# A vision transformer block on one core: image tiles 3 and 4 issued earlier, folded weights copied earlier

**Profiler page.** How to read it: one execution, slowest core, us unless ns; L and a number is a source line. 1 busy time by engine, 2 the same in 40 slices (tenths; PEclk the granted TensorE clock), 3 DMA queues, 4 the chain that set the end, 5 groups by cost and what they waited for, 6 DMA issues and landing times. The chain is left out here.

```text
span 226.1 us, 5724 instructions
## 1 busy us (share of the span) xinstructions
PE 210.4 (93%) x2301; PEld 191.7 (85%) x2301; DVE 149.7 (66%) x379; ACT 117.9 (52%) x252; POOL 32.4 (14%) x34
## 2 busy tenths in 40 slices
PE   7998899892998999999999999999999999799994
PEld 3776899772888889999999999999999988689894
DVE  1003575871869877877787778777877877866634
ACT  2000306751155881598159715971596398277670
POOL 9001022192002001200120012001200100101000
PEclk9999999996799999999999999999999999999999
DMA  6999802935351131332230023002300122010001
GB/s 176 362 165 390 366 16 40 352 78 111 96 103 63 38 31 44 97 94 22 72 35 3 3 71 36 2 3 77 29 3 3 38 49 23 0 38 3 3 35 52
DMA packets 35226, 18.20 MB, mean 80 GB/s; under 512 B 27776, under 2 KB 32768, under 8 KB 35072
## 3 DMA queue, kind: packets, MB, share of 16 engines
q1 hardware_dynamic: 34832, 17.77, 29.3%
q10 hardware_dynamic: 368, 0.07, 0.2%
HBM read 14.56 MB, written 3.27 MB: 79 GB/s over the span
## 5 line engine op out<-in xcount | busy, mean ns | idle before, releaser
L1072 POOL TENSOR_TENSOR rstd<-ve,mhalf 128x2 f32<-128x2 f32 (+1 forms) x18 | 12.6, 701 | 176.2 <-DVE ve L820 176.2
L268 PE MATMUL d<-wf,x_s 128*128 128x192 f32 x168 | 30.3, 331 | 1.6 <-DVE wf L892 1.6
L666 ACT ACTIVATE xs<-xn 128x384 fp32r<-128x384 f32 (+1 forms) x18 | 9.1, 505 | 41.1 <-DVE xn L826 41.1
L268 PEld LDWEIGHTS d<-wf,x_s 128*128 128x128 f32 x168 | 27.0, 190 | 2.9 <-DVE wf L892 2.0
L924 DVE TENSOR_TENSOR gl_lo<-pinv_s,gl_hi 128x512 fp32r<-128x512 f32 (+1 forms) x26 | 17.7, 681 | 17.5 <-ACT gl_hi L682 17.5
L268 PE MATMUL d<-xT,win_hi 128*128 128x256 f32 x138 | 26.2, 286 | 0.0
L268 PE MATMUL d<-w_s,gl_hi 128*128 128x384 f32 x90 | 21.4, 353 | 0.1
L268 PEld LDWEIGHTS d<-xT,win_hi 128*128 128x128 f32 x138 | 20.1, 188 | 1.3 <-ACT xT L662 0.3
L867 DVE TENSOR_SCALAR kbd<-kT,mask_s 96x544 f32<-96x544 f32 x48 | 20.3, 490 | 0.7 <-ACT kT L640 0.7
L268 PE MATMUL d<-xT,wqkv_hi 128*96 128x256 f32 (+1 forms) x90 | 19.3, 294 | 1.0 <-ACT xT L662 1.0
L678 ACT ACTIVATE pinv_s<-d,bin_s 128x256 f32<-128x256 f32 x46 | 19.0, 464 | 1.1 <-PE d L268 1.0
(11 more groups left out here) (138 smaller groups left out, 434.6 us busy)
## 6 DMA issues: line engine op xcount, KB each, us to landing
x_s<-xt SPq DMA_DIRECT2D x8, 768.0 KB, 6.4
wt_s<-wt SPq DMA_DIRECT2D x8, 288.0 KB, 4.9
v_dram<-wt_s SPq DMA_DIRECT2D x8, 192.0 KB, 3.0
vbd<-v_dram SPq DMA_DIRECT2D x96, 16.0 KB, 2.0
out_p<-wt_s SPq DMA_DIRECT2D x8, 192.0 KB, 1.9
wt_s<-win SPq DMA_DIRECT2D x1, 1152.0 KB, 7.6
pinv_s<-pinvt SPq DMA_DIRECT2D x8, 128.0 KB, 5.2
wqkv_raw<-wqkv SPq DMA_DIRECT2D x1, 864.0 KB, 12.3
```

What stands on the lines that cost most here:

```text
L268: return pe.matmul(out, lhsT, rhs, start=start, stop=stop)
L666: return act.activation(xs[:, at:at + n, 0, :], xn[:, at:at + n, :], ACT.Copy)
L1072: pool.tensor_tensor(rstd[:, ln, at:at + n], ve[:, ln, at:at + n], mhalf[:, 0:n], ALU.pow).then_inc(pool_rstd, 1)
```

**Old kernel.**

- median of 3 runs: 230.28 us
- the profiled execution, its own time: 227.94 us
- its span in the profile: 226.1 us
- TensorE matmul / VectorE / ScalarE busy: 93% / 66% / 52%
- granted TensorE clock, mean; 50 to 57 us; 57 to 62 us: 0.985; 0.67; 0.77
- DMA busy, 37 to 41 us; 41 to 45 us; 45 to 50 us: 0.55; 1.00; 0.38
- VectorE, class token's `xs1` low part (L832): 21.73 to 22.09 us
- VectorE, the four copies to `wf` (L892): 22.00 to 23.54 us
- TensorE, group 1's embedding, second tile (L268): 30.27 to about 32.3 us
- queue: `win` issued; images 3 and 4 issued: 22.06 us; 38.78 to 39.69 us
- queue: class token's 6 placements; late weights issued: 33.41 to 37.17 us; 37.27 to 38.74 us

**Task.**

```python
w = einsum('po,eco->ecp', pinv, proj_weight)                 # fold: 1024 -> 256 pixels
h = einsum('bcipjq,ecpq->bije', x_patches, w) + proj_bias    # embed
h = concatenate([broadcast_to(cls_tok), h], axis=1)          # 17 tokens an image
h = h + attn(layernorm(h), w_qkv, b_qkv, w_out, b_out)       # 12 heads of 16
h = h + gelu(layernorm(h) @ in_weight.T + in_bias) @ out_weight   # 768 hidden
```

**Change tried.** Two blocks move, and nothing is computed otherwise. In the queue's program the loads of images 3 and 4 stand right behind that of `win`, ahead of the class token's value and the late weights. In VectorE's program the four copies of the folded weights stand ahead of the class token's normalisation and of the low part of its split; its statistics stay in front.

```diff
             sp.wait_ge(pe_fold, 4)
             sp.dma_start(win_raw, win).then_inc(win_in, 16)
-
+            load_x(3)
+            load_x(4)
 
             sp.wait_ge(dve_cls_val, 1)
             sp.dma_start(vcls_dram, vcls[:]).then_inc(vcls_stored, 16)
...
             for dst, src in ((wout_s[:], wout), (bin_s[:], bin_), (w2_raw, w2)):
                 sp.dma_start(dst, src).then_inc(late_in, 16)
-            load_x(3)
-            load_x(4)
             place_v(0)
...
             stats(lambda t: hcls, 0, 1)
-            normalise(lambda t: hcls, xn1, 0, 1, ("cls", 0)).then_inc(dve_cls_xn, 1)
-            dve.wait_ge(act_cls_hi, 1)
-            low(xs1, xn1, 1).then_inc(dve_cls_lo, 1)
             for n in range(4):
                 dve.wait_ge(pe_fold, n + 1)
                 dve.tensor_copy(wf[:, n // 2].rearrange("p c e -> p (c e)")[:, (n % 2) * 288:(n % 2 + 1) * 288],
                                 fold_ps[n][:, 0:288]).then_inc(dve_fold, 1)
+            normalise(lambda t: hcls, xn1, 0, 1, ("cls", 0)).then_inc(dve_cls_xn, 1)
+            dve.wait_ge(act_cls_hi, 1)
+            low(xs1, xn1, 1).then_inc(dve_cls_lo, 1)
             dve.wait_ge(act_w, 1)
```

**Outcome.** Run time went down by 1.1%.

The changed kernel took 226.77 us (median of 4 runs, 226.17 to 228.39) against 230.25 us, a ratio of 0.9891 with a 95% interval of 0.9842 to 0.9940. A larger set on another chip put it at 226.70 us (12 runs) against 229.06 us (28 runs of the kernel before): ratio 0.9892, interval 0.9858 to 0.9926. The ratios go by the fast runs and are not quotients of the medians, which lie 3.5 us apart in the first set and 2.4 us in the larger one. By both ratios the gain is 1.1%, about 2.5 us. The forecast was 228.4 us, within 225.5 to 230.4.

What follows compares the result with a forecast made beforehand. Past its start the kernel was taken as bound by the nearly always busy tensor engine. PV was to start near 53.5, 1.9 us earlier, with about that gained at the end: 228.4 us, range 225.5 to 230.4 us.

Steps and rivals of the forecast that it cites:

- the tensor engine's first wait: TensorE's 1.57 us wait for the folded weights' copies before the first embedding; copying first should end them some 0.9 us sooner.
- the second wait: TensorE's 5.05 us wait, until 55.38, for the first group's values before PV; said to absorb the work brought forward up to 50 us.
- The prediction's sum for the whole change: Queue chain to first PV: class value lands 35.4, values' store issued 40.8, lands 45.3; PV near 53.5, 1.9 us earlier.
- the exchange: On the queue: values' store lands 4.5 us after issue without images ahead, but is issued later; class value lands 35.4, not 33.41.
- the 8.3 us from landing to PV: Time from the first group's values' store landing (47.07) to PV starting (55.38) before the change, with twelve placing issues following the store.
- what reaches the end: At the kernel's end: the gain was taken as about PV's whole 1.9 us shift.
- TensorE's clock: Behind the wait ahead of the first PV: nothing counted for the clock, since most of that wait stays.

**Why the prediction was right, and where a step of it was wrong.**

**The main cause of the gain is the copies of the folded weights, moved ahead of the class token's norm.** With the copies moved alone the kernel took 226.73 us against 229.06 (ratio 0.9917, 95% interval 0.9885 to 0.9949), and both parts together 226.70 us (0.9892, 0.9858 to 0.9926). With the two image loads moved alone it took 227.69 us (0.9954, 0.9919 to 0.9990). Side by side on that chip the copies alone are 0.95 us faster than the loads alone, by the means, with about 0.7 us either way. What the loads add on top of the copies was not resolved: the medians with and without them differ by 0.03 us.

**Right: the tensor engine's first wait.** The prediction said that copying first brings the first embedding forward by 0.9 us. The idle time ahead of it fell from 1.57 and 1.43 us in the two traces of before to 0.55 us in every trace with the copies moved, also when the fold of the weights, which comes ahead of the copies, ended 1.1 us later.

**Wrong: that the second wait absorbs it.** The prediction said that the 0.9 us are lost in TensorE's 5 us wait ahead of the first PV, the product of the softmaxed scores and the values. But that wait ends when a chain of the DMA queue ends, and that chain starts with the store of the class token's value, which comes earlier with the first embedding. With the copies alone that store was issued 0.5 to 0.7 us earlier, counted from the end of the fold, the first group's values landed 0.8 to 1.0 us earlier, and the kernel gained 0.8%. A wait absorbs a gain only if what ends the wait does not move with it.

**Half right: the loads.** The prediction's sum for the whole change had the class value's store land at 35.4 us, the values' store issued at 40.8 and landed at 45.3; the trace shows 35.62, 40.98 and 45.33. That these agree within about 0.2 us is in part luck: the fold ended 0.35 us earlier in this trace than before, and counted from its end the class value landed 0.6 us later than the sum had it and the values 0.4 to 1.0 us later, over two traces. The prediction named the exchange correctly: image 4 ahead of the class value's store makes it land in 4.2 us instead of 1.5 and every issue behind it later, while the values' store lands in 4.3 to 4.9 us instead of 7.1 to 7.2. What it did not see is that the two nearly cancel. With the loads alone the values' store was issued 2.3 to 2.4 us later behind the fold and landed only 0.05 to 0.3 us earlier. The 1.9 us of the sum (45.3 and the 8.3 us from landing to PV are 53.6, so 1.8 us) held 0.8 us that came from the copies: it let image 4 be issued behind an embedding that ends at 31.5 instead of 32.3. So the sum carried through the second wait what its words said that wait absorbs, and about 1 us was left for the loads, where 0.05 to 0.3 us was measured at the values' landing.

The traces show that image 4, 768 KB, issued just ahead of the class value's store adds 4.17 - 1.53 = 2.64 us to it. The Trainium skill, "DMA: Bandwidth & Descriptors", section "Anatomy of one DMA — SWDGE (gpsimd) path", gives a fit for transfers that GpSimd issues: about 2 us fixed and the bytes at 436 GB/s. These are issued by SyncE's queue; at that rate the 768 KB would take an estimated 1.8 us. The trace does not agree with the rate alone, and the measurement decides.

That this delay is image 4's was shown by moving it alone behind the values: the class value's store landed in 1.53 us again, the values landed 3.4 to 4.0 us earlier behind the fold than with the change, and PV waited 1.6 us instead of 3.8 to 4.4. The time was 225.84 us (0.9879, 0.9833 to 0.9924), which is not told apart from the change. Most of the gain was given back at the next group, whose values then stood behind two images in the queue: their store took 6.7 us instead of 5.0, and TensorE waited 3.21 us for their placements.

**Mis-sized: what reaches the end, and the clock.** The prediction let all of PV's shift reach the end and counted nothing for TensorE's clock. PV moved by 2.5 us between the first traces of the kernel before and after, the output projection behind it and all later work by 1.6. Against the second trace of before they moved by 1.3 and 0.9 us. The windows of half a microsecond of TensorE (window, its length and busy time with the number of instructions, then the granted clock, the DMA engines' busy share and GB/s) show the clock. Before:

```profile
51.50:52.00 0.50, 0.00 (x0) 1.00 0.36 33
52.00:52.50 0.50, 0.00 (x0) 0.93 0.36 34
...
58.50:59.00 0.50, 0.50 (x10) 0.50 0.00 0
59.00:59.50 0.50, 0.50 (x28) 0.74 0.18 17
59.50:60.00 0.50, 0.50 (x17) 1.00 0.18 16
```

After:

```profile
51.50:52.00 0.50, 0.00 (x0) 0.82 0.46 42
52.00:52.50 0.50, 0.00 (x0) 0.50 1.47 104
...
58.00:58.50 0.50, 0.50 (x3) 0.50 0.33 30
58.50:59.00 0.50, 0.50 (x4) 0.85 0.39 36
59.00:59.50 0.50, 0.50 (x5) 1.00 0.33 30
```

The granted clock fell from its full to its half level (2.4 and 1.2 GHz) while TensorE idled, near 52.4 us before and 51.8 us after, and rose again near 59.3 and 58.7 us, so it was at half for 6.8 us both times, although the work resumed at 55.38 and 52.86. So 3.9 us of work ran at half clock before and 5.8 us after: half of the difference, 0.95 us, fits the 0.9 us that PV gained and the output projection did not. With added matmuls that kept TensorE busy through the wait the clock stayed at 1.00 and the output projection came 7.2 us behind PV, against 8.6 to 9.1 before and 9.5 to 9.7 with the change. Those matmuls also made PV start 1.4 to 1.9 us later than with the change, and the whole took 0.9900 of the time before, no less than the change, so what the half clock costs at the end was not measured apart.

**The size, and why it came near.** The forecast gain was 1.9 us, the measured one about 2.5 us, so it was too small by a quarter. That it came so near is partly luck. It held about 1 us for the loads, most of which the queue does not show; it let the copies' 0.8 us through against its own words; and the clock, set at nothing, counts in both directions. In the pair of traces PV moved by 2.5 us, more than forecast, of which 0.8 us lie behind the last placement and 0.35 us in the fold, and 0.9 us of it was lost to the half clock.

**The clock of the timed runs.** The timed runs gain more than the traces show, and the granted clock on record for each says where to look. In the larger set 14 of the 28 executions of the kernel before had a mean clock of 0.977 or 0.978 and took 229.35 to 230.69 us; 13 had 0.985, as its two traces did, and took 227.65 to 228.76. With the copies alone none of 11 was that low, with the loads alone 2 of 12, with the whole change 1 of 12. At 0.985 the medians are 228.23 us before, 228.01 with the loads alone, 226.83 with the copies alone and 226.81 with the whole change. So at the same clock the copies are worth 1.4 us and the loads 0.2, and the other 0.9 us of the 2.4 between the medians goes with executions of the kernel before that spent longer at half clock: by estimate, from 1 - 0.978 over a span of 228 us, about 10 us instead of 6.8.

**What stays open.** No kept trace is of an execution at 0.978, so where its added time at half clock lies, and why the changed kernel seldom has it, is not shown. The two profiled executions of the kernel before took 227.94 and 227.32 us, below its median of 229.06, and PV's start behind the fold differed by 1.1 us between them, of which 0.9 us lie behind the issue of the last placement, where one landed late.

**What to carry to other kernels.**

Before calling a gain absorbed by a later wait, follow what ends that wait back to its start: if the start is moved too, the gain passes through. In a queue that issues in program order, moving a large load ahead of a small store that others depend on delays that store (here by 2.6 us) and every issue behind it; look for a place behind the dependent chain, and then check the next group's chain, which stands behind the same load. Compare traces from a common event (here the end of the fold) and take at least two traces of each kernel before a microsecond is believed. Compare the granted clock of the timed runs too, since a trace shows the clock of one execution only.

**What the runs showed of the hardware that I had not expected.**

The stretch at half clock did not end with the wait: the work resumed 2.5 us earlier after the change, but the clock rose only 0.6 us earlier, so a shorter wait bought more work at half clock. In the trace with image 4 behind the values, where TensorE idled for 1.6 us ahead of the first PV, it stayed at 1.00 through that wait. Around the next one, of 3.21 us, it fell at 65.8 us, when the work had already resumed at 64.27, and rose at 69.2.

VectorE's normalisation of group 2 took from 1.96 to 5.40 us for the same two instructions, by how they met the two large subtractions of GpSimd. The timelines of VectorE and of GpSimd after the change:

```profile
45.88 5.40 DVE L825 TENSOR_SCALAR xn<-h_s,mv,rstd 128x192 f32<-128x192 f32 x2
```

```profile
45.03 3.47 POOL L1091 TENSOR_TENSOR win_lo<-wt_s,win_hi 128x1536 fp32r<-128x1536 f32 x1
48.56 2.61 POOL L1094 TENSOR_TENSOR w_s<-wqkv_raw,w_s 128x1152 fp32r<-128x1152 f32 x1
```

The two instructions took 2.74 us each and ended at 48.62 and 51.28 us, each 0.1 us behind one of GpSimd's (48.50 and 51.17). In the second trace of the change GpSimd paused for 0.4 us between the two, and VectorE's took 1.67 and 0.37 us. The Trainium skill, "SBUF — State Buffer", section "SBUF: two separate sides", says that a VectorE instruction in a two-port mode, or with two inputs in SBUF against a GpSimd instruction that reads SBUF, and a GpSimd instruction shut each other out of one shared pair of ports for a whole instruction. The rows agree with that, though none shows the mode that VectorE's instructions ran in. It did not hold up TensorE here: the first PV started at 52.86 with its placements, and the transposes of the next softmax step followed at 54.30 without a wait.
